# A reordered front with logits from un-normed rows, and a last hidden chunk shared by w1 and w3, in a conv, attention and mixture-of-experts kernel

**Trace summary.** The page is one execution under the profiler, slowest core; times in us unless marked ns, Lnnn a source line. Parts: engine busy times, 40 slices in busy tenths (PEclk is TensorE's granted clock), DMA queues, the critical chain, the costliest instruction groups (busy, mean ns, idle before and its releaser), DMA issues.

```text
span 212.3 us, 4434 instructions
## 1 busy us (share of the span) xinstructions
PE 194.0 (91%) x1537; PEld 132.1 (62%) x1537; DVE 111.6 (53%) x405; ACT 93.9 (44%) x229; POOL 82.2 (39%) x91
## 2 busy tenths in 40 slices
PE   7899999998986889378899999999999999999894
PEld 3477775664654335253777677767777767888543
DVE  2578879456868239457344444544444553555200
ACT  2011465637264140131556566555555565666102
POOL 6111101011077677857603333334434435433500
PEclk9999999999998899857999999999999999999999
DMA  6998000000000000473892337418444463770053
GB/s 158 408 357 275 5 0 0 3 0 0 0 16 29 24 21 26 131 251 85 260 295 83 103 81 233 114 51 247 138 140 136 128 175 111 241 244 15 19 178 124
DMA packets 11556, 26.03 MB, mean 123 GB/s; under 512 B 3360, under 2 KB 6432, under 8 KB 11408
## 3 DMA queue, kind: packets, MB, share of 16 engines
q1 hardware_dynamic: 9264, 23.41, 35.4%
q0 software_dynamic: 2272, 2.36, 3.3%
HBM read 22.88 MB, written 7.55 MB: 143 GB/s over the span
## 4 chain that ended last, share of the span: by engine, by line
PE 79%; POOL 6%; issue 6%; DVE 5%; ACT 3%; POOLq 0%; DVEq 0%
PE bank L867 20%; PE bank L880 14%; PE bank L868 8%; PE bank L685 7%; PE bank L737 5%; POOL xs L325 4%; PE bank L788 4%; PE bank L854 3%; PE bank L757 3%; PE bank L773 3%; PE bank L810 2%; PE bank L896 2%; PE bank L782 1%; DVE xrow L525 1%; POOL ln_rs L315 1%
## 5 line engine op out<-in xcount | busy, mean ns | idle before, releaser
L671 DVE TENSOR_TENSOR hbuf<-hbuf,bank 128x512 f32<-128x512 f32 (+1 forms) x72 | 42.3, 588 | 51.6 <-ACT hbuf L415 50.2
L867 PE MATMUL bank<-xT,wbuf 64*128 64x256 f32 (+1 forms) x288 | 60.6, 350 | 1.9 <-issue 1.0
L868 PE MATMUL bank<-xT,wbuf 64*128 64x256 f32 (+1 forms) x288 | 62.2, 355 | 0.0
L337 POOL DMA_INDIRECT ys<-yrow,xsl x39 | 37.3, 957 | 58.8 <-DVE yrow L663 54.0
L867 PEld LDWEIGHTS bank<-xT,wbuf 64*128 64x128 f32 x288 | 44.9, 187 | 10.0 <-issue 9.4
L415 ACT ACTIVATE hbuf<-bank 128x512 f32<-128x512 f32 (+1 forms) x72 | 37.2, 517 | 28.7 <-PE bank L868 28.0
L868 PEld LDWEIGHTS bank<-xT,wbuf 64*128 64x128 f32 x288 | 44.1, 187 | 0.0
L325 POOL DMA_INDIRECT xs<-xrow,pos x32 | 31.7, 992 | 18.4 <-DVE pos L555 9.7
L880 PE MATMUL bank<-hbuf,wbuf 128*64 128x256 f32 (+1 forms) x288 | 30.6, 348 | 0.0
L685 PE MATMUL bank<-busy 128*128 128x512 bf16 x88 | 26.1, 450 | 1.5 <-DVE busy L604 1.5
L880 PEld LDWEIGHTS bank<-hbuf,wbuf 128*64 128x64 f32 x288 | 17.3, 136 | 8.2 <-issue 2.6
(11 more groups left out here) (142 smaller groups left out, 233.6 us busy)
## 6 DMA issues: line engine op xcount, KB each, us to landing
wbuf<-in_wall SPq DMA_DIRECT2D x24, 576.0 KB, 4.0
xs<-in_fill SPq DMA_DIRECT2D x4, 1138.5 KB, 12.8
yfin<-ys SPq DMA_DIRECT2D x4, 256.0 KB, 4.1
xsl<-xs SPq DMA_DIRECT2D x15, 66.0 KB, 3.7
ys<-yrow,xsl POOLq DMA_INDIRECT x39, 3.1
span_sb<-in_wspan SPq DMA_DIRECT2D x1, 576.0 KB, 4.9
xin<-in_x SPq DMA_DIRECT2D x4, 128.0 KB, 2.9
xs<-xrow,pos POOLq DMA_INDIRECT x32
```

The costliest lines, as they stand in the source:

```text
L337: g.indirect_dma_start(ys, bass.IndirectOffsetOnAxis(ap=dest, axis=0), yrow[:, s % YRING, a, :], None).then_inc(ys_out[s % YRING], 16)
L671: v.tensor_tensor(hbuf[:, q % HRING, 0:wide2], hbuf[:, q % HRING, 0:wide2], bank[PAIRS_UP + i][:, 0:wide2], ALU.mult).then_inc(S["h_ready" ...
L867: t.matmul(bank[i][:, half], wbuf[0:C, s % WRING, col:col + P], xT[0:C, s % 2, 0:rows], start=True, stop=True)
L868: last = t.matmul(bank[PAIRS_UP + i][:, half], wbuf[C:P, s % WRING, col:col + P], xT[C:P, s % 2, 0:rows], start=True, stop=True)
```

**Old kernel.**

| | us |
|---|---|
| median of 3 runs (lowest to highest) | 215.01 (214.18 to 218.2) |
| the profiled execution's own time | 214.44 |
| its span | 212.3 |
| TensorE busy (matmul / weight load) | 194.0 / 132.1 |
| VectorE / ScalarE / GpSimd busy | 111.6 / 93.9 / 82.2 |
| TensorE busy from 85 to 95 us, granted clock there | 5.41, 0.66 |
| TensorE busy from 120 to 160 us, granted clock there | 40.00, 1.00 |

**Reference program.**

```python
x = x + conv(_gn(x))                      # 16 groups of 3x3 taps made from the pixel itself
t = _to_tokens(x)                         # (8, 256, 64)
n = _ln_t(t)
scores = (n @ wa)[:, :, None] + (n @ wb)[:, None, :] + (n * wc) @ n.T
attn = softmax(scores) @ n
cat = concatenate([n, attn])
z, r, f = tanh(cat @ z_w.T + z_b), sigmoid(cat @ r_w.T + r_b), sigmoid(cat @ f_w.T + f_b)
t = t + r * n + f * z
n2 = _ln_t(t)
probs = softmax(n2 @ router_w.T)          # 8 experts
gates = top 2 of probs, divided by their sum
h = silu(n2 @ w1[e].T) * (n2 @ w3[e].T)   # hidden width 682
t = t + sum over the two experts of gate * (h @ w2[e].T)
```

**Change tried.**

- Router logits are made from `t2`, the rows before the second norm. `fo` multiplies the mixed values with a wider operand (half an identity and half the centred router weights, 72 columns in place of 64), `nl` gives the part that comes from the first norm's rows, `nls` scales that by the first norm's standard deviation and `lga` adds both. The best two are taken from these unscaled logits; `gsh` multiplies their differences by the second norm's factor. Stages n2T, n2e and lg are gone; `cw` and `cwe` make the centred weights once.
- The norms `n1` and `n2` go from VectorE to ScalarE (scale and bias), with the bias made by `nb1` and `nb2`; so does the softmax scaling of one half (`nm1`).
- `U` and `Z` write one image's columns in partitions 64 to 127 and the other's in 0 to 63; `ue` and `tz` become two instructions.
- The first loads are split anew, the span weights come earlier and in 66 rows in place of 128, and all four orders are new; `heads_2` moves from before block 3's norm to the end of VectorE's list.
- In the expert loop the last chunk's 128 columns hold 42 of w1 and 42 of w3. Both halves of the array have the same weights, and each takes half of the rows. Silu and product of the last pair become three instructions each; the last `down` uses 64 partitions.

```diff
-FRONT_PE = """gna_0 early_6 hid_0 early_2 tx_0 kmAB_0 gna_1 kmCD_0 ttA_0 ttB_0 kmE_0 ttD_0 hid_1 ttC_0 ttE_0 kmAB_1 tx_1 hid_2
-kmCD_1 ttB_1 kmE_1 ttC_1 ttA_1 ttD_1 hid_3 ttE_1 n1T_0 kmAB_2 tx_2 S0_0 S1_0 ttB_2 kmCD_2 n1T_1 kmE_2 ttA_2
-ttD_2 ttC_2 PT1_0 ttE_2 kmAB_3 PT0_0 S1_1 S0_1 U0_0 kmCD_3 U1_0 PT1_1 tx_3 kmE_3 RF_0 ttB_3 Z_0 PT0_1 n1T_2
-ttA_3 ttC_3 ttD_3 ttE_3 fo_0 S0_2 U0_1 S1_2 U1_1 RF_1 n2T_0 Z_1 PT0_2 lg_0 PT1_2 U0_2 U1_2 rkb_0 rka_0 fo_1 RF_2
-n1T_3 Z_2 S0_3 S1_3 fo_2 late_2 n2T_1 lg_1 PT0_3 rkb_1 U0_3 rka_1 late_5 PT1_3 late_2 U1_3 RF_3 n2T_2 Z_3 lg_2
-late_4 rkb_2 fo_3 rka_2 tot_2 late_14 n2T_3 lg_3 late_4 rkb_3 rka_3""".split()
-FRONT_DVE = """gnm_0 gnv_0 xn_0 gnm_1 tpA_0 gnv_1 tpB_0 tpD_0 xn_1 tpC_0 tpE_0 xn_2 xn_3 st1_0 tpA_1 tpB_1 mv1_0 ve1_0 tpC_1
-tpD_1 n1_0 tpE_1 st1_1 mv1_1 ve1_1 tpA_2 tpB_2 n1_1 mx1_0 mx0_0 tpD_2 tpC_2 nm1_0 tpE_2 nm0_0 tpA_3 tpB_3 st1_2
-mx1_1 mx0_1 mv1_2 ve1_2 nm1_1 tpD_3 nm0_1 n1_2 tpE_3 tpC_3 mix_0 t2_0 st2_0 mx0_2 mv2_0 ve2_0 st1_3 mx1_2 n2_0
-nm0_2 mv1_3 nm1_2 ve1_3 mix_1 top_0 oh_0 gsh_0 n1_3 gt_0 t2_1 pos_0 st2_1 mv2_1 ve2_1 mix_2 mx0_3 n2_1 t2_2
-mx1_3 st2_2 nm0_3 top_1 gsh_1 oh_1 mv2_2 gt_1 pos_1 ve2_2 nm1_3 n2_2 top_2 mix_3 gsh_2 oh_2 gt_2 pos_2 t2_3
-st2_3 mv2_3 ve2_3 heads_2 n2_3 top_3 oh_3 gsh_3 gt_3 pos_3""".split()
-FRONT_ACT = """hidr_0 hidr_1 ttok_0 hidr_2 hidr_3 ttok_1 q_0 k_0 ex1_0 ex0_0 q_1 k_1 pe1_0 ttok_2 pe0_0 ex1_1 ex0_1 ue_0 pe1_1
-trf_0 tz_0 pe0_1 q_2 k_2 ttok_3 ex0_2 ue_1 ex1_2 trf_1 n2e_0 tz_1 pe0_2 pe1_2 gex_0 ue_2 trf_2 q_3 k_3 tz_2
-ex0_3 n2e_1 ex1_3 pe0_3 gex_1 pe1_3 ue_3 trf_3 n2e_2 tz_3 gex_2 n2e_3 gex_3""".split()
-FRONT_POOL = """gnp_0 gnp_1 pow1_0 pow1_1 pow1_2 pow2_0 pow1_3 sc0_0 pow2_1 sc1_0 sc2_0 sc3_0 sc0_1 pow2_2 sc1_1 sc2_1 sc3_1
-sc0_2 pow2_3 sc1_2 sc2_2 sc3_2 sc0_3 sc1_3 sc2_3 sc3_3""".split()
-
-
-BANK = dict(gna=7, hid=7, lg=7, rkb=7, tx=3, n1T=4, U0=4, fo=4, n2T=4, S0=5, PT0=5, RF=5, S1=6, PT1=6, Z=6)
-READ_BY = dict(gna="gn_avg", hid="hidr", lg="top", rkb="pos", tx="ttok", n1T="k", U0="ue", fo="t2", n2T="n2e", S0="ex0",
-               PT0="pe0", RF="trf", S1="ex1", PT1="pe1", Z="tz")
+FIRST, EARLY = AT_COL["wred"].start, AT_COL["cen"].start
+
+WARM_FIRST, WARM_LAST, WARM_END = 5, 10, 32
+
+
+
+FRONT_PE = """gna_0 early_7 hid_0 early_1 kmAB_0 tx_0 gna_1 early_1 kmCD_0 ttA_0 kmE_0 ttB_0 hid_1 ttD_0 ttC_0 ttE_0 cw_0
+kmAB_1 hid_2 tx_1 kmCD_1 ttA_1 kmE_1 ttD_1 ttB_1 ttE_1 n1T_0 kmAB_2 ttC_1 hid_3 S0_0 S1_0 tx_2 kmCD_2 kmE_2
+ttB_2 PT0_0 ttA_2 PT1_0 kmAB_3 U_0 ttD_2 ttE_2 ttC_2 n1T_1 RF_0 Z_0 nl_0 S1_1 S0_1 fo_0 nl_1 n1T_2 kmCD_3 PT1_1
+tx_3 PT0_1 kmE_3 S1_2 rkb_0 U_1 rka_0 RF_1 Z_1 nl_2 ttE_3 S0_2 fo_1 PT1_2 ttA_3 ttD_3 ttB_3 ttC_3 PT0_2 rkb_1
+U_2 late_4 rka_1 RF_2 Z_2 n1T_3 late_4 S0_3 S1_3 fo_2 late_6 rkb_2 late_4 rka_2 PT1_3 nl_3 late_2 PT0_3 U_3
+late_2 RF_3 Z_3 tot_2 late_4 fo_3 rkb_3 late_3 rka_3""".split()
+FRONT_DVE = """gnm_0 gnv_0 xn_0 gnm_1 tpA_0 gnv_1 tpB_0 tpD_0 xn_1 tpC_0 tpE_0 xn_2 st1_0 tpA_1 mv1_0 ve1_0 tpB_1 tpD_1 nb1_0
+tpE_1 xn_3 tpC_1 tpA_2 tpB_2 st1_1 mx0_0 mx1_0 mv1_1 nm0_0 nr1_0 ve1_1 tpE_2 tpD_2 tpC_2 nb1_1 tpB_3 tpA_3 st1_2
+mv1_2 ve1_2 nls_0 nb1_2 mix_0 mx1_1 mx0_1 t2_0 lga_0 nr1_1 st2_0 nm0_1 mv2_0 ve2_0 nls_1 top_0 gsh_0 nb2_0 oh_0
+gt_0 mx1_2 pos_0 tpE_3 tpC_3 tpD_3 mix_1 nr1_2 nls_2 mx0_2 t2_1 st2_1 nm0_2 mv2_1 ve2_1 lga_1 st1_3 mv1_3 ve1_3
+top_1 nb2_1 oh_1 nb1_3 gsh_1 pos_1 gt_1 mix_2 mx0_3 mx1_3 t2_2 st2_2 mv2_2 lga_2 ve2_2 top_2 nr1_3 oh_2 gsh_2
+nb2_2 pos_2 gt_2 nm0_3 mix_3 nls_3 lga_3 top_3 oh_3 t2_3 st2_3 mv2_3 ve2_3 gsh_3 nb2_3 gt_3 pos_3 heads_2""".split()
+FRONT_ACT = """hidr_0 hidr_1 ttok_0 cwe_0 n1_0 hidr_2 k_0 q_0 ttok_1 hidr_3 ex0_0 ex1_0 nm1_0 pe0_0 pe1_0 n1_1 ue_0 ttok_2 k_1
+q_1 tz_0 trf_0 n1_2 ex1_1 ex0_1 nm1_1 q_2 k_2 pe1_1 pe0_1 gex_0 n2_0 ue_1 ex1_2 trf_1 tz_1 nm1_2 ex0_2 pe1_2
+ttok_3 pe0_2 ue_2 n2_1 gex_1 n1_3 trf_2 q_3 k_3 tz_2 ex0_3 ex1_3 nm1_3 gex_2 n2_2 pe1_3 pe0_3 ue_3 trf_3 tz_3
+gex_3 n2_3""".split()
+FRONT_POOL = """gnp_0 gnp_1 pow1_0 pow1_1 pow1_2 pow2_0 sc0_0 sc1_0 sc2_0 pow2_1 pow1_3 sc3_0 sc0_1 sc1_1 sc2_1 pow2_2 sc3_1
+sc0_2 sc1_2 sc2_2 sc3_2 pow2_3 sc0_3 sc1_3 sc2_3 sc3_3""".split()
+
+
+BANK = dict(gna=7, hid=7, cw=7, nl=7, rkb=7, tx=3, n1T=4, U=4, fo=4, S0=5, PT0=5, RF=5, S1=6, PT1=6, Z=6)
+READ_BY = dict(gna=["gn_avg"], hid=["hidr"], cw=["cwe"], nl=["nls"], rkb=["pos"], tx=["ttok"], n1T=["q", "k"], U=["ue"],
+               fo=["lga", "t2"], S0=["ex0"], PT0=["pe0"], RF=["trf"], S1=["ex1"], PT1=["pe1"], Z=["tz"])
...
+            sp.dma_start(par[:, 0:FIRST], packed[:, 0:FIRST]).then_inc(S["avg_in"], 16)
             load_x(0)
-            sp.dma_start(par[:, 0:EARLY], packed[:, 0:EARLY]).then_inc(S["early_in"], 16)
+            sp.dma_start(par[:, FIRST:EARLY], packed[:, FIRST:EARLY]).then_inc(S["early_in"], 16)
+            for o in (0, C):
+                held = slice(o, o + 2 * HID + 1)
+                sp.dma_start(span_sb[held, :], wspan[held, :]).then_inc(S["span_in"], 16)
             for p in range(1, BLOCKS):
                 load_x(p)
-            sp.dma_start(span_sb[:], wspan).then_inc(S["span_in"], 16)
...
+                elif name == "cwe":
+                    act.wait_ge(S["cw"], 1)
+                    a.copy(rwc[:], bank[7][0:C, 0:EXPERTS])
+                    a.mul(cols["lgw"], bank[7][:, 0:EXPERTS], 0.5).then_inc(S["cwe"], 1)
+                elif name in ("n1", "n2"):
+                    i = int(name[1]) - 1
+                    act.wait_ge(S[f"nb{i + 1}"], n + 1)
+                    for t in range(TILES):
+                        turned, src = ((n1[:, n, t], t_tok), (xrow[:, n, t, :, 0:C], t2))[i]
+                        last = a.activation(turned, src[:, n, t:t + 1, :].to_broadcast([P, 2, C]), ACT.Identity,
+                                            bias=ln_nb[:, i, n, t:t + 1], scale=ln_rs[:, i, n, t:t + 1])
+                    last.then_inc(S[name], 1)
...
-                    act.wait_ge(S["U1"], n + 1)
-                    a.copy(kT[C:P, n, :], bank[4][C:P, :]).then_inc(S["ue"], 1)
+                    act.wait_ge(S["U"], n + 1)
+                    a.copy(kT[C:P, n, 0:PX], bank[4][C:P, 0:PX])
+                    a.copy(kT[C:P, n, PX:TOK], bank[4][0:C, PX:TOK]).then_inc(S["ue"], 1)
...
-                    a.activation(kT[C:P, n, :], bank[6][C:P, :], ACT.Tanh, bias=cols["b_z"][C:P]).then_inc(S["tz"], 1)
-                elif name == "n2e":
-                    act.wait_ge(S["n2T"], n + 1)
-                    a.copy(n2T[:, n, :], bank[4][0:C, :]).then_inc(S["n2e"], 1)
+                    a.activation(kT[C:P, n, 0:PX], bank[6][C:P, 0:PX], ACT.Tanh, bias=cols["b_z"][C:P])
+                    a.activation(kT[C:P, n, PX:TOK], bank[6][0:C, PX:TOK], ACT.Tanh, bias=cols["b_z"][0:C]).then_inc(S["tz"], 1)
+                elif name in ("nm0", "nm1"):
+                    r = int(name[2])
+                    act.wait_ge(S[f"rs{r}"], n + 1)
+                    for i in range(2):
+                        last = a.mul(prob[:, n, r, i, :], prob[:, n, r, i, :], rsum[:, n, r, i:i + 1])
+                    last.then_inc(S[name], 1)
...
-                    wide2 = 2 * parts(s) * P
-                    a.activation(hbuf[:, q % HRING, 0:wide2], bank[i][:, 0:wide2], ACT.Silu).then_inc(S["silu_ready"], 1)
+                    rows = parts(s) * P
+                    if i < PAIRS_UP - 1:
+                        a.activation(hbuf[:, q % HRING, 0:2 * rows], bank[i][:, 0:2 * rows], ACT.Silu).then_inc(S["silu_ready"], 1)
+                        continue
+                    a.activation(hbuf[:, q % HRING, 0:rows], bank[i][:, 0:rows], ACT.Silu)
+                    for k in range(2):
+                        src, to = slice(rows, rows + rows // 2), slice(rows + k * rows // 2, rows + (k + 1) * rows // 2)
+                        last = a.activation(hbuf[C:P, q % HRING, to], bank[i + k * PAIRS_UP][0:C, src], ACT.Silu)
+                    last.then_inc(S["silu_ready"], 1)
...
+                elif name in ("nb1", "nb2"):
+                    i = int(name[2]) - 1
+                    dve.wait_ge(S[f"pow{i + 1}"], n + 1)
+                    v.scalar_tensor_tensor(ln_nb[:, i, n], ln_mv[:, i, n, :, 0], -1.0, ln_rs[:, i, n],
+                                           ALU.mult, ALU.mult).then_inc(S[name], 1)
+                elif name == "nls":
                     dve.wait_ge(S["pow1"], n + 1)
-                    for t in range(TILES):
-                        last = v.tensor_scalar(n1[:, n, t], t_tok[:, n, t:t + 1, :].to_broadcast([P, 2, C]), ln_mv[:, 0, n, t, 0:1],
-                                               ln_rs[:, 0, n, t:t + 1], ALU.subtract, ALU.mult)
-                    last.then_inc(S["n1"], 1)
+                    v.tensor_tensor(ln_sd[:, n], ln_ve[:, 0, n], ln_rs[:, 0, n], ALU.mult).then_inc(S["lnsd"], 1)
+                    dve.wait_ge(S["lnsd"], n + 1)
+                    dve.wait_ge(S["nl"], n + 1)
+                    v.tensor_tensor(lg1[:, n], bank[7][:, 0:TILES * EXPERTS].rearrange("p (t e) -> p t e", e=EXPERTS),
```

(149 more changed lines are left out.)

4 lines of the change are left out of this document (1 added, 3 removed).

**Effect.** Slower: a run takes 5.4% more time than it did.

The changed kernel took 227.06 us (median of 10 runs, 225.78 to 230.44) against 218.18 (214.18 to 225.99) for the kernel before in the same comparison: a ratio, over the fast runs of both, of 1.054, 95% interval 1.0486 to 1.0595. It is slower. The profiled execution took 226.48 us over a span of 224.7.

A forecast was written before the change was run, and what follows sets the result against it. GpSimd's scatters were taken to set the loop's start, TensorE to bound the loop from 99.1 to about 199.6 us. 215.0 - 9.5 (front) - 0.6 (loop) = 204.9, predicted 205 us, 199.5 to 211 in 8 of 10.

The forecast's parts named there:

- the forecast gain of 0.6: Expert loop: -3.3 us over 15 long slots, +2.2 over nine short ones, +0.5 for the last slot's drain; sum -0.6 us.
- the gain in `up`: Expert loop, long slots: the last chunk's two 0.22 us pairs halve, 0.22 us off each of 15 slots, -3.3 us.
- the price on ScalarE: Short slots: one 0.38 us Silu becomes three, +0.3 us; nine slots each lose about 0.25 us, +2.2.
- 0.24 us of spare time: ScalarE in short slots: time free before the next output copy, against 0.57 us in long slots.
- GpSimd's gain alone: Front: first scatter near 49.5 us, 24 scatters and three powers 35 us, loop start 89.5 instead of 99.1, -9.5 us.
- just hidden: Front: the head-slot table comes after block 3's positions, so weights load later, expected to cost no time.
- The forecast's own way to the other side: Delayed block 3 and late table hold first weights until about 101 us, short slots lose 0.35: about 218; slower overall 0.08.

**Why the prediction was wrong.**

The forecast was 205 us, 10 faster than 215.0, within 199.5 to 211; measured were 227.06 us and a ratio of 1.054 (1.0486 to 1.0595). The main cause of the slower time is the shared last chunk, and in it the last `down` matmul. With the new front and the old chunk the kernel took 217.46 us, 1.012 of the kernel before; the chunk adds the other 9 to 10 us. The miss against the forecast is larger, 22 us, and two steps share it about equally. By the traces the loop started 10.7 us later than forecast, its first two slots took 2.6 us more than before, and the rest of the loop took 101.1 us in place of 91.8 (92.4 before, less the forecast gain of 0.6), 9.3 more.

**The step that failed in the loop: `down` was not in the sum.** The forecast counted only what the chunk takes from `up` and gives to ScalarE. But the last `down` now reads 64 partitions (a 64x64 piece of the array) beside a partner that still reads 128 (128x64). The two no longer run side by side. `down` went from 1.45 to 2.01 us in each long slot and from 0.81 to 1.16 in each short one, and long slots from 4.85 to 5.21. With the last `down` on 128 partitions again and nothing else changed in the loop, it was back at 1.45 and 0.81 us and the long slot at 4.64. With both of the last pair on 64 partitions it took 1.59 us in a long slot: of the 0.56 us lost, 0.42 is lost overlap, 0.14 the change of shape. The Trainium skill says on its page TensorEngine Tiling (Array Packing), in Tiling Modes, Key Properties: "Changing tiling mode (not just tile) drains the TensorE". The trace agrees: weight loads pause for 0.39 us ahead of the 64x64 piece, as they do ahead of `up`, the other change of shape. A drain between the two pieces of the pair would account for the lost overlap as well as for the 0.14 us; the page gives no figure for either. The forecast has no term for `down` and no reason for leaving it out; the diff shows the change as one slice, with less arithmetic.

**Right: the gain in `up`, and, once `down` is restored, the price on ScalarE.** The forecast took 0.22 us off each long slot; with the last `down` on 128 partitions it was 4.85 to 4.64, 0.21. It added about 0.25 us to each short slot, because the split Silu stands ahead of the copies that TensorE needs; with that `down` short slots took 2.97 us against 2.68, 0.29 more, and TensorE's `up` started 0.1 us behind these copies. The size was in part luck: 0.25 does not follow from the 0.3 us added and the 0.24 us of spare time that the forecast set beside it, and the two small Silus, put at 0.21 us each, took 0.32 together. Gain and price cancel: from the third slot on the loop took 92.3 us so, 92.4 before. The forecast for the loop, -0.6 us, would have been near had `down` stayed. In the changed kernel the same stretch took 101.1 us, and there the short slot's 2.98 us is the work of `down`, which ends after the copies and hides ScalarE's price.

**Right up to the scatters, wrong at the start of the loop.** The first scatter was expected at 49.5 us and came at 47.22, where it stood at 59.05 before; 24 scatters and three powers were put at 35 us and took 34.9. The last one ended at 82.12 us, 11.9 earlier than before. The loop was expected to start at 89.5 us, GpSimd's gain alone, and started at 100.20. Two parts of that step failed. First, the forecast noted that TensorE's own chain (totals of all blocks, then filler) had ended at the same moment as the scatters, and then moved only the scatters. The totals wait for block 3's positions and came 6.9 us earlier (87.68 for 94.56), so TensorE was done only at 92.56. Second, the later table of the head slots, which the forecast called "just hidden", was not. It was written at 89.6 us, behind block 3's positions; then the queue issued three weight loads, and the first rows, issued behind them at 94.02, landed at 100.06, while TensorE stood idle for 7.64 us. The totals that the table needs come from blocks 0 to 2, whose last positions stood at 70.1 us. With the table made there and nothing else changed the kernel took 219.05 us, and the loop started 4.9 us behind the totals of all blocks, in place of 12.5. With the last `down` on 128 partitions as well it started at 93.64 us, behind TensorE's 4.9 us of totals and filler: 5.5 us earlier than before the change, not 9.5.

**Not foreseen: the first slots at half clock.** TensorE's granted clock fell from 1.00 to 0.50, the lower of its two levels, around its 4.37 us wait for block 3's positions, and was 0.50 from 88 to 106 us, through the wait for the rows and into the loop. An `up` piece took 0.43 us from one to the next, where it took 0.21 at full clock before the change. The first two slots took 10.97 us against 8.38. Before the change the clock was low too (0.51 from 88 to 98 us), but back at 1.00 from 100 us on, when the first `up` began. The wait for rows is not all that kept it low: with the table early and the last `down` on 128 partitions there was none, the clock was still 0.50 from 90 to 98 us, and the first two slots took 10.0. The earlier start put them into the low stretch.

The forecast's own way to the other side, 218 us, named the late table and the short slots, but not `down`. With the table early and the last `down` on 128 partitions the kernel took 208.25 us, 0.966 of the time before (0.9563 to 0.9764): of the 9.5 us that the forecast saw at the start of the loop 5.5 were there, behind the order of one table.

**What to carry to other kernels.**

When a matmul's operand is cut to fewer partitions, look at its neighbours in the array first: a half-size piece beside a full-size one can cost more than the zeros it leaves out, so keep a pair of column halves alike, if need be with zeros. When a front becomes faster, follow every input of the next stage (rows, tables, weights and the queue they share), since the one that was hidden before sets the start now. Where two chains end at the same moment, forecast both: the start moves only as far as the later one. When one instruction is split in three, look for what stands behind it on that engine and who waits for it.

**What the runs showed of the hardware.**

- Two fp32 `down` matmuls of 256 columns in column halves of the array overlapped when both read 128 partitions (pair after pair, 1.45 us for three pairs) or both the upper 64 (1.59 us with one more change of shape), and not when one read 128 and the other 64 (2.01 us). Weight loads paused for 0.38 or 0.39 us at these changes of shape. In a long slot of the kernel before there is one such pause, between `down` and `up`:

```profile
123.77 0.18 PEld L867 LDWEIGHTS bank<-xT,wbuf 64*128 64x128 f32 x1 [0.39 <-issue]
```

In the changed kernel there are two, the first ahead of the smaller piece:

```profile
123.30 0.19 PEld L948 LDWEIGHTS bank<-hbuf,wbuf 64*64 64x64 f32 x2 [0.39 <-issue]
123.87 0.18 PEld L934 LDWEIGHTS bank<-xT,wbuf 64*128 64x128 f32 x1 [0.38 <-issue]
```

- In the changed kernel a transfer of 66 KB, issued behind three of 576 KB, landed after 6.04 us; the median of such transfers in that execution was 3.6 us.
- A ScalarE instruction on 64 partitions and 64 columns was not a quarter of one on 128 by 128: two of them ended 0.32 us after the first began, the one of 128 by 128 took 0.28.
